# Eight-core cross-attention and FFN kernel: the order of the first layer's beginning

## The chip, the cores and the metric

The kernel runs on the 8 cores of one Trainium2 chip. Each core writes the output of 4 of the 32 batches, but the first layer is computed by every core for all 32 batches, because the quantised FFN behind it needs the largest magnitude over the whole tensor. The cores exchange nothing. The metric is the device time in microseconds of the slowest core, the median of several runs.

## The reference

Two layers are applied to x of 32 batches x 128 tokens x 128 features, with a context tensor of the same shape:

```
x = x + xattn0(layernorm(x), ctx, ctx)      # 16 heads of 8, q/k/v/o biases
x = x + ffn0(layernorm(x))                  # int8 fake-quantised SwiGLU, inner 352; scales need max|.| over all tokens
x = x + xattn1(layernorm(x), ctx, ctx)      # masked
x = x + moe1(layernorm(x))                  # 16 experts, top 4, plus a shared expert
```

Attention is `softmax(q k^T / sqrt(8)) v` per head, projected by Wo.

## The kernel before

One instruction stream is written by hand for each engine: TensorE (PE), VectorE (DVE), ScalarE (ACT), GpSimd (POOL) and the SyncE DMA queue (SP). Each stream is a loop over steps `s`, and the streams meet only at semaphores. In layer 0 `s` runs from `START = -12` to `LAST = 38`. Step `s` makes the scores of batch `s`, their row maxima, the transposed scores and exponentials of batch `s - 3`, the product with the values of batch `s - 4`, and the output projection, residual and output statistics of batches `s - 5` and `s - 6`. Four batches are a chunk `c`; keys, values, transposed x and queries of a chunk (the four "pieces" of `PIECES`) are made ahead of it, at steps `4c-5` to `4c-2`, and for chunk 0 at steps -9 to -6.

What the change touches, by engine, in the order in which each engine runs it:

- SP: before the loop all eight chunks of x are loaded (L337 to L339), with the first two chunks of the context between them. In the loop come, for chunk 0, the store of the keys to a scratch in DRAM (`store_k`, s = -4), the load back in the layout for the transposed scores (`load_k`, s = -2), the same for the queries (`store_q`, s = -1; `load_q`, s = 0), then the keys of chunk 1 (s = 0), context chunk 2 and the row of maxima of batch 0 (`store_maxima`, s = 1, L333), and so on.
- DVE: `stats_in` and `moments_in` (L751, L755) take the layernorm statistics of batch `b` at the step in `stats_step`: `b - 12` for the first ten batches, `b - 11` after that. In every step the order is: `normalise` (L781, L783), first half of the maxima (L793), residual (L801), input statistics, output statistics, second half of the maxima, the moments, then `spread_k` (L772, four products in f16 that put one head's keys each into KD, at s = 3 for chunk 1 and s = 4c-4 from chunk 2 on), `make_low` (L762), and `chunk_max` (L814).
- POOL: `normalise_in(c)` (L385 to L393) stands at position 4c-8 of its loop and waits for the moments of the chunk's last batch; `add_bias(c)` (L413) stands at 4c-2; `normalise_out(c)` (also L385 to L393) at 4c+10; loading and splitting of the expert weights (L430, L431, L421, L423) at 4, 12, 20 and 7, 15, 23. POOL has few waits and so runs from one to the next. Ahead of the loop `prepare_pool` clears tiles and sets a row of KP[0] and KP[1] (L961, L966); at s = -3 the second query tile is cleared (L437).
- PE: idle products `warm(n)` (L947) before the first real product, and `WARM_FILL = 3` of them twice in each of the steps 0 to 2. `turn_biases` (L583, L584) at s = 2 puts the two output biases through Wo.
- ACT: the first query tile is cleared at s = -5 (L719); at s = 2 the biases are copied (L736) and the clip factors exponentiated.

Of the kernel before, what the change touches and what calls it, by code (L numbers as in the profile page):

```python
# [36 lines left out]
CB = 4  # L37
CT = CB * S
NC = B // CB
# [10 lines left out]
MROW = 3 * R  # L50
# [5 lines left out]
MSCALE = 1024.0  # L56
# [22 lines left out]
def build(nc, x, ctxT, w, consts, outT):  # L79
    ds = bass.ds  # L80
    with ExitStack() as top:
# [6 lines left out]
        X = sb("X", [P, B, D])  # L88
# [30 lines left out]
        KP = [KPB[:, u] for u in range(2)]  # L119
# [54 lines left out]
        WEIGHTS_FROM = B - 1  # L174
        LEAD = 11
        WARM_START, WARM_FILL, WARM_FFN, WARM_DOWN, WARM_L1, WARM_MOE = 10, 3, 5, 7, 9, 5
        WARM_AFTER_DOWN, WARM_STEP = 11, 1

        def layer(L):
# [5 lines left out]
            first = L == 0  # L185
# [20 lines left out]
            for b in range(nb if first else 0):  # L206
                stats_step.setdefault(b - (12 if b < 2 * CB + 2 else LEAD), []).append(b)
            LAST = nb + TL + 3

            def max_bank(b, half):  # L210
# [18 lines left out]
            with ExitStack() as own:  # L229
# [48 lines left out]
                with nc.Block() as block:  # L278
                    @block.sync
                    def _(sp):  # L280
                        def load_ctx(c):
# [4 lines left out]
                            sp.dma_start(CX[:, c % 2, :], ctxT[:, col * CT:(col + 1) * CT]).then_inc(cx_in[c % 2], 16)  # L286

                        def store(c, piece, stores, done):

                            if first:  # L290
                                sp.wait_ge(kept, order[c, piece] + 1)
                            else:
                                sp.wait_ge(kept, 4)
                            for n, (dst, src) in enumerate(stores):
                                if n == len(stores) - 1:
                                    if first:
                                        sp.wait_ge(low, low_order[c, piece] + 1)
                                    else:
                                        sp.wait_ge(low, 2)
                                sp.dma_start(dst, src).then_inc(done, 16)  # L300
# [35 lines left out]
                        if first:  # L336
                            for n in range(NC):  # L337
                                sp.dma_start(X[:, CB * n:CB * (n + 1), :],
                                             x[CB * n:CB * (n + 1)].rearrange("b s d -> s b d")).then_inc(x_in[n], 16)  # L339
                                if n < 2:  # L340
                                    load_ctx(n)
                        for s in range(START, LAST):
# [15 lines left out]
                            if alive(s - 1):  # L358
                                store_maxima(s - 1)
                            if first and 0 <= s - 8 < len(ffn_loads):  # L360
                                dst, src = ffn_loads[s - 8]
                                sp.dma_start(dst, src).then_inc(ffn_in, 16)
# [7 lines left out]
                    def _(pool):  # L370
# [62 lines left out]
                        if first:  # L433
                            prepare_pool(pool, root)
                            for s in range(START, LAST + 3):
                                if s == -3:
                                    nc.gpsimd.memset(QDW[:, 1, :], 0.0).then_inc(zeroed[1], 1)  # L437
                                for c in range(chunks):
# [17 lines left out]
                    def _(pe):  # L456
# [147 lines left out]
                        for s in range(START, LAST):  # L604
                            t_, o = s - TL, s - TL - 1
                            if alive(s):
                                scores(s, 0)
                            if first and 0 <= s < TL:
                                warm(WARM_FILL)
# [22 lines left out]
                            if first and s == LAST - 1:  # L632
# [4 lines left out]
                                ffn_weights_tensor(pe)  # L637
                            if first and s == 2:
                                turn_biases()
# [8 lines left out]
                    def _(act):  # L648
# [67 lines left out]
                        for s in range(START, LAST):  # L716
                            t_, o = s - TL, s - TL - 1
                            if first and s == -5:
                                nc.scalar.activation(QDW[:, 0, :], onesf[:, 0:1].to_broadcast([P, NG * HG * CT // 2]),  # L719
                                                     ACT.Copy, scale=0.0).then_inc(zeroed[0], 1)  # L720
# [11 lines left out]
                            for c, p in at_step.get(s, []):  # L732
                                keep_piece(c, p)
                            if first and s == 2:
                                act.wait_ge(biases_mm, 1)
                                nc.scalar.copy(BO[:, :, :], bank[7][:, 0:2 * D]).then_inc(biases_made, 1)  # L736
                                act.wait_ge(clips_in, 16 * len(clip_loads))
                                nc.scalar.activation(SIG[:, :], clips[:, :], ACT.Exp, scale=-1.0).then_inc(expd, 1)
# [8 lines left out]
                    def _(dve):  # L747
# [88 lines left out]
                        for s in range(START, LAST):  # L836
# [32 lines left out]
                            if first:  # L869
# [3 lines left out]
                                for c in range(chunks - 1):  # L873
                                    if s == 4 * c + CB + TL + 6:
                                        chunk_max(c)
                        if first:
                            for weight_step in weight_steps[2 * (LAST - WEIGHTS_FROM):]:
                                weight_step()
                            for c in range(chunks - 1):
                                if 4 * c + CB + TL + 6 >= LAST:  # L880
                                    chunk_max(c)
# [73 lines left out]
        def prepare_pool(pool, root):  # L955
# [8 lines left out]
            own_power(pool, root)  # L964
            pool.wait_ge(root, 2)
            nc.gpsimd.memset(KP[1][MROW:MROW + 1, :, :], MSCALE).then_inc(rows_set[1], 1)  # L966
            pool.wait_ge(rows_set[1], 1)

# [697 lines left out]
```

## Time and profile before

| | |
|---|---|
| median of 3 runs | 322.47 us (322.45 to 323.55) |
| the profiled execution | 325.86 us |
| span of its slowest core | 323.4 us (all cores: 317.4 to 323.4) |
| PE / DVE / ACT / POOL busy on the slowest core | 84% / 74% / 59% / 45% |
| mean granted TensorE clock of the cores | 0.905 to 0.936 |

All durations below come from the one profiled execution, which took 325.86 us against a median of 322.47 us without the profiler; its span is 2.5 us shorter than its time. Layer 0 fills the stretch from about 20 to 182 us, the FFN follows to about 230 us, then layer 1 and the experts. A busy share over the whole span says little here: which wait ends last has to be read stage by stage.

### The profile page before, as it was taken

To read this page: it belongs to the slowest core of one execution; us is meant where nothing else is said; L and a number is where in the kernel's file an instruction comes from. 1 tells how busy PE (TensorE), PEld (TensorE's weight loads), DVE (VectorE), ACT (ScalarE), POOL (GpSimd) and SP (SyncE) were. 2 spreads that over 40 slices of the span, in tenths; PEclk is the share of its full clock that TensorE was granted. 3 is DMA by queue.
4 is the path that set the end of the run, shared out by engine and by line. 5 is a ranking of instruction groups with operands and counts; after the bars stand their busy time and mean duration, and the time that the engine had idled before them with its cause. 6 is when DMAs were issued, how large, how long until landed. Compare 5 with 4: busy or idle time off the path is not lost. (4 is left out here: it accounts for less than half of the span.)

```text
span 323.3 us, 6654 instructions; the slowest of 8 cores (317.4 to 323.4 us)
## 1 busy us (share of the span) xinstructions
PE 272.7 (84%) x2276; PEld 153.6 (48%) x2276; DVE 240.6 (74%) x573; ACT 190.5 (59%) x395; POOL 144.4 (45%) x193
## 2 busy tenths in 40 slices
PE   5797799999999999999979659673899966799995
PEld 4464365655556465555545444222842543344431
DVE  0897888989999898888997846997577243865453
ACT  1262477787777777777778348992025743364442
POOL 8366564881898449751225103643410001044462
PEclk9599789999999999999999756998799995998887
DMA  7946517525563346415101000000011000000000
GB/s 152 250 143 178 150 35 237 156 76 167 158 189 99 105 128 206 132 35 151 48 4 51 3 0 0 0 2 2 0 50 50 3 2 0 0 2 0 0 2 32
DMA packets 24419, 24.24 MB, mean 75 GB/s; under 512 B 3665, under 2 KB 22418, under 8 KB 24002
## 3 DMA queue, kind: packets, MB, share of 16 engines
q1 hardware_dynamic: 23280, 19.62, 22.1%
q0 software_dynamic: 528, 3.34, 2.9%
q10 hardware_dynamic: 578, 0.86, 0.9%
q8 instruction: 18, 0.29, 0.4%
q14 instruction: 15, 0.12, 0.1%
HBM read 16.33 MB, written 7.34 MB: 73 GB/s over the span
## 5 line engine op out<-in xcount | busy, mean ns | idle before, releaser
L793 DVE TENSOR_REDUCE M<-PS 128x8 f32<-128x1024 f32 x72 | 87.4, 1219 | 7.6 <-PE PS L507 5.7
L682 ACT ACTIVATE PT<-PS 128x512 f32<-128x512 f32 x144 | 82.6, 602 | 13.8 <-PE PS L526 13.1
L526 PE MATMUL PS<-QDW,KPB 97*128 97x512 f16 x144 | 55.0, 391 | 2.8 <-DMA QDW<-MT 2.1
L550 PE MATMUL PS<-PT,VR 128*25 128x128 f32 x1152 | 39.4, 278 | 0.0
L550 PEld LDWEIGHTS PS<-PT,VR 128*25 128x25 f32 x1152 | 29.3, 104 | 6.9 <-issue 3.4
L507 PE MATMUL PS<-KD,HL 32*128 32x512 f16 x144 | 28.7, 390 | 3.9 <-DVE KD L772 2.1
L1397 POOL TENSOR_TENSOR HLE<-HE,HH 128x512 f16<-128x512 f32 x15 | 17.3, 1155 | 32.7 <-ACT HH L1484 32.6
L693 ACT COPY OT<-PS 128x256 f32<-128x256 f32 x36 | 13.4, 372 | 23.8 <-PE PS L550 23.8
L385 POOL TENSOR_TENSOR NWT<-MV,CONST 128x4 f32<-128x4 f32 x14 | 2.8, 201 | 53.3 <-DVE MV L755 27.3
L526 PEld LDWEIGHTS PS<-QDW,KPB 97*128 97x128 f16 x144 | 13.3, 97 | 26.2 <-issue 16.0
L947 PE MATMUL PS<-onesf 128*128 128x128 f32 x132 | 23.5, 333 | 1.8 <-DVE onesf L935 1.1
L147 POOL TENSOR_TENSOR RSTD<-VAR,CONST 128x4 f32<-128x4 f32 x4 | 4.1, 1020 | 43.1 <-DVE VAR L136 43.1
L947 PEld LDWEIGHTS PS<-onesf 128*128 128x128 f32 x132 | 20.5, 237 | 4.3 <-issue 3.1
L1547 DVE TENSOR_TENSOR HE<-HU,PS 128x512 f32<-128x512 f32 x16 | 10.9, 687 | 15.0 <-POOL HLE L1397 10.7
L666 ACT ACTIVATE HL<-PS,packed 128x512 f16<-128x512 f32 x17 | 11.7, 686 | 15.0 <-PE PS L476 10.4
L1484 ACT CAST HH<-HE 128x512 f16<-128x512 f32 x17 | 10.5, 618 | 15.6 <-DVE HE L1547 15.6
L762 DVE SCALAR_TENSOR_TENSOR HL<-PS,packed,HL 128x512 f16<-128x512 f32 x17 | 12.7, 748 | 7.3 <-ACT HL L666 7.3
L781 DVE RECIPROCAL REC<-PS 128x16 f32<-128x16 f32 x36 | 9.0, 250 | 11.9 <-PE PS L562 11.8
L507 PEld LDWEIGHTS PS<-KD,HL 32*128 32x128 f16 x144 | 6.9, 91 | 21.6 <-issue 12.0
L1325 ACT ACTIVATE SL<-PS,SWX 128x512 f32<-128x512 f32 (+1 forms) x24 | 16.5, 746 | 0.3 <-PE PS L1277 0.2
L1277 PE MATMUL PS<-XQ,WGT 128*128 128x512 bf16 (+1 forms) x24 | 10.7, 445 | 6.2 <-ACT XQ L1316 3.2
L1403 PE MATMUL PS<-XHR,experts_hi 128*128 128x512 f16 x34 | 14.4, 424 | 1.5 <-DVE XLR L1558 1.4
(221 smaller groups left out, 611.8 us busy)
## 6 DMA issues: line engine op xcount, KB each, us to landing
k_scratch<-HL SPq DMA_DIRECT2D x27, 128.0 KB, 2.7
KPB<-k_scratch SPq DMA_DIRECT2D x9, 384.0 KB
q_scratch<-HL SPq DMA_DIRECT2D x27, 128.0 KB, 2.9
QDW<-q_scratch SPq DMA_DIRECT2D x36, 96.0 KB
w_raw<-in_w POOLq DMA_DIRECT2D x3, 1024.0 KB, 6.0
CX<-in_ctxT SPq DMA_DIRECT2D x9, 256.0 KB, 3.3
X<-in_x SPq DMA_DIRECT2D x8, 256.0 KB, 7.8
packed<-in_packed ACTq DMA_DIRECT2D x1, 581.0 KB
```

The source lines that it names most:

```text
L507: ins = nc.tensor.matmul(bank[at + k], HL[rows, u, q_hi, tok], KD[rows, u, :, tok], start=first, stop=True, tile_position=(rows.start, 0))
L526: nc.tensor.matmul(bank[2 + g % 2], KP[u][0:MROW + 1, g, tok], QD[u][0:MROW + 1, g, :, tok], start=first, stop=True).then_inc(st_mm, 1)
L550: ins = nc.tensor.matmul(bank[4][32 * c:32 * c + VS, half * S:(half + 1) * S], values[:, start:start + VS], PT[:, b % 2, n // HG, n % HG * ...
L666: ins = nc.scalar.activation(HL[:, u, part, :], src, ACT.Identity, bias=bqk[:, weights, bias:bias + 1])
L682: nc.scalar.activation(PT[:, b % 2, g, :], bank[2 + g % 2], ACT.Exp, scale=SCALE).then_inc(exped, 1)
L693: nc.scalar.copy(OT[:, b % 2, :], bank[4][:, 0:2 * S]).then_inc(ot_kept, 1)
L762: nc.vector.scalar_tensor_tensor(HL[:, u, part + 1, :], piece_bank(c, p), bqk[:, weights, bias:bias + 1], HL[:, u, part, :], ALU.add, ALU. ...
L793: nc.vector.tensor_reduce(M[:, b % 2, 2 * HG * half:2 * HG * (half + 1)], PS[:, at:at + 1024].rearrange("p (h t) -> p h t", t=S), AX.X, AL ...
L947: nc.tensor.matmul(bank[7][:, 3 * P:4 * P], onesf[:, :], onesf[:, :], start=True, stop=True)
L1325: nc.scalar.activation(SL[0:rows, m % RING, :], bank[m % 2][0:rows, :], ACT.Silu, scale=SWX[0:rows, i:i + 1]).then_inc(silu, 1)
L1397: return engine.tensor_tensor(HL[:, j % SLOTS, :], HE[:, j % SLOTS, :], HH[:, j % SLOTS, :], ALU.subtract)
L1403: nc.tensor.matmul(out, weights[0][:, e, :], hi, start=first, stop=False, skip_group_check=True)
```

## The change

Eight edits, all in layer 0 or just before it:

1. SP loads only chunks 0 and 1 of x ahead of the loop; chunks 2 to 7 are loaded at steps -4, -1, 0, 1, 2 and 3, behind the stores and loads of those steps.
2. The input statistics of batch `b` are taken at step `max(b - 9, 0)` from batch 8 on.
3. `chunk_max(c)` moves from step 4c+13 to 4c+14.
4. 26 idle products instead of 10 at the start.
5. `turn_biases` moves on PE from step 2 to step -6 (behind the product of the first queries), its copy on ACT from step 2 to step -5.
6. PE waits at step 0, behind the first scores, for the copied biases.
7. ACT clears the first query tile at step START instead of -5.
8. POOL sets the row of KP[1] at step -3, behind `normalise_in(1)` and ahead of clearing the second query tile, instead of in `prepare_pool`.

```diff
-        LEAD = 11
-        WARM_START, WARM_FILL, WARM_FFN, WARM_DOWN, WARM_L1, WARM_MOE = 10, 3, 5, 7, 9, 5
+        LEAD = 9
+        WARM_START, WARM_FILL, WARM_FFN, WARM_DOWN, WARM_L1, WARM_MOE = 26, 3, 5, 7, 9, 5
...
-                stats_step.setdefault(b - (12 if b < 2 * CB + 2 else LEAD), []).append(b)
+                stats_step.setdefault(b - 12 if b < 2 * CB else max(b - LEAD, 0), []).append(b)
             LAST = nb + TL + 3
+
+            X_AT = (-4, -1, 0, 1, 2, 3)
...
+                        def load_x(n):
+                            sp.dma_start(X[:, CB * n:CB * (n + 1), :],
+                                         x[CB * n:CB * (n + 1)].rearrange("b s d -> s b d")).then_inc(x_in[n], 16)
...
                         if first:
-                            for n in range(NC):
-                                sp.dma_start(X[:, CB * n:CB * (n + 1), :],
-                                             x[CB * n:CB * (n + 1)].rearrange("b s d -> s b d")).then_inc(x_in[n], 16)
-                                if n < 2:
-                                    load_ctx(n)
+                            for n in range(2):
+                                load_x(n)
+                                load_ctx(n)
...
                             if alive(s - 1):
                                 store_maxima(s - 1)
+                            if first and s in X_AT:
+                                load_x(2 + X_AT.index(s))
...
                                 if s == -3:
+                                    pool.wait_ge(xn0, 2)
+                                    nc.gpsimd.memset(KP[1][MROW:MROW + 1, :, :], MSCALE).then_inc(rows_set[1], 1)
+                                    pool.wait_ge(rows_set[1], 1)
                                     nc.gpsimd.memset(QDW[:, 1, :], 0.0).then_inc(zeroed[1], 1)
...
                                 scores(s, 0)
+                            if first and s == 0:
+
+                                pe.wait_ge(biases_made, 1)
                             if first and 0 <= s < TL:
                                 warm(WARM_FILL)
...
-                            if first and s == 2:
+                            if first and s == -6:
                                 turn_biases()
...
-                            if first and s == -5:
+                            if first and s == START:
                                 nc.scalar.activation(QDW[:, 0, :], onesf[:, 0:1].to_broadcast([P, NG * HG * CT // 2]),
...
-                            if first and s == 2:
+                            if first and s == -5:
                                 act.wait_ge(biases_mm, 1)
...
-                                    if s == 4 * c + CB + TL + 6:
+                                    if s == 4 * c + CB + TL + 7:
                                         chunk_max(c)
...
             own_power(pool, root)
-            pool.wait_ge(root, 2)
-            nc.gpsimd.memset(KP[1][MROW:MROW + 1, :, :], MSCALE).then_inc(rows_set[1], 1)
-            pool.wait_ge(rows_set[1], 1)
```

## Rows read from the trace of the kernel before

**Rows 1.** Timeline: start, duration, engine, line, operation; the FFN's first row, cores 1, 7.

```profile
186.45 0.16 DVE L1164 TENSOR_REDUCE AMX<-CMX 128x1 f32<-128x8 f32 x1 [0.32 <-PEq L278]
190.86 0.16 DVE L1164 TENSOR_REDUCE AMX<-CMX 128x1 f32<-128x8 f32 x1 [0.32 <-PEq L278]
```

**Rows 2.** Timeline of core 1: maxima of batches 9 to 15, spread of the keys, chunk maximum.

```profile
60.59 1.21 DVE L793 TENSOR_REDUCE M<-PS 128x8 f32<-128x1024 f32 x1
66.44 1.23 DVE L793 TENSOR_REDUCE M<-PS 128x8 f32<-128x1024 f32 x1 [0.37 <-PE PS L507]
69.50 1.21 DVE L793 TENSOR_REDUCE M<-PS 128x8 f32<-128x1024 f32 x1
77.58 1.11 DVE L772 TENSOR_SCALAR KD<-HL,packed 128x512 f16<-128x512 f16 x4
79.10 1.21 DVE L793 TENSOR_REDUCE M<-PS 128x8 f32<-128x1024 f32 x1
82.26 0.66 DVE L814 TENSOR_REDUCE CMX<-XOWN 128x1 f32<-128x512 f32 x1
88.24 1.21 DVE L793 TENSOR_REDUCE M<-PS 128x8 f32<-128x1024 f32 x1
```

**Rows 3.** Timeline of core 1: POOL's chain behind batch 23's moments, and a DMA issue.

```profile
82.62 0.62 POOL L430 DMA_DIRECT2D w_raw<-in_w  x1
95.03 1.23 DVE L793 TENSOR_REDUCE M<-PS 128x8 f32<-128x1024 f32 x1
96.51 0.20 POOL L385 TENSOR_TENSOR NWT<-MV,CONST 128x4 f32<-128x4 f32 x1 [0.17 <-DVE MV L755]
101.39 0.20 POOL L385 TENSOR_TENSOR NWT<-MV,CONST 128x4 f32<-128x4 f32 x1
104.14 1.04 POOL L392 TENSOR_TENSOR X<-X,MV 128x512 f32<-128x512 f32 x1
106.26 1.26 POOL L413 TENSOR_TENSOR X<-X,BO 128x512 f32<-128x512 f32 x1
```

**Rows 4.** Timeline of core 7, steps 3 to 5: a spread that meets POOL's work.

```profile
34.04 3.54 DVE L772 TENSOR_SCALAR KD<-HL,packed 128x512 f16<-128x512 f16 x4
35.86 1.31 POOL L413 TENSOR_TENSOR X<-X,BO 128x512 f32<-128x512 f32 x1
38.45 1.22 DVE L793 TENSOR_REDUCE M<-PS 128x8 f32<-128x1024 f32 x1 [0.20 <-PE PS L507]
45.28 1.21 DVE L793 TENSOR_REDUCE M<-PS 128x8 f32<-128x1024 f32 x1
```

**Rows 5.** Timeline of core 7 from the start to step 3.

```profile
1.13 4.63 PE L947 MATMUL PS<-onesf 128*128 128x128 f32 x20 [1.13 <-DVE onesf L935]
8.31 0.29 DVE L751 BATCH_NORM_STATS2 STATS<-X 128x6 f32<-128x128 f32 x1 [6.86 <-DMA X<-in_x]
12.10 1.89 DVE L823 TENSOR_SCALAR XN<-X,MEAN,RSTD 128x128 f32<-128x128 f32 x4
17.60 0.94 PE L947 MATMUL PS<-onesf 128*128 128x128 f32 x6
26.79 1.02 PE L483 MATMUL PS<-XNT,packed 128*128 128x512 f32 x2
29.32 0.37 ACT L736 COPY BO<-PS 128x256 f32<-128x256 f32 x1 [0.78 <-PE PS L584]
31.01 1.01 PE L526 MATMUL PS<-QDW,KPB 97*128 97x512 f16 x2 [1.51 <-DMA QDW<-MT]
```

**Rows 6.** Timeline of core 1: first statistics, maxima of batch 5, an undisturbed normalisation.

```profile
8.76 0.29 DVE L751 BATCH_NORM_STATS2 STATS<-X 128x6 f32<-128x128 f32 x1 [7.30 <-DMA X<-in_x]
42.08 1.22 DVE L793 TENSOR_REDUCE M<-PS 128x8 f32<-128x1024 f32 x1
184.30 1.11 DVE L889 TENSOR_SCALAR X<-X,MEAN,RSTD 128x128 f32<-128x128 f32 x4
```

**Rows 7.** The page's DMA issues: count, KB each, median us to landing.

```profile
X<-in_x SPq DMA_DIRECT2D x8, 256.0 KB, 7.8
```

More of the change, by code:

```diff
@@ L879, in _ @@
                             for c in range(chunks - 1):
-                                if 4 * c + CB + TL + 6 >= LAST:
+                                if 4 * c + CB + TL + 7 >= LAST:
                                     chunk_max(c)
```

## The prediction

> **What bounds the kernel now.** I read three views: the timeline of the beginning on a core whose granted clock stayed high (core 7), the timeline of one period of four batches in the middle of layer 0 (core 1), and the first row of the FFN on both.
>
> The last shows what a gain at the start is worth. The maxima of batch 5 start at 42.08 on core 1 and 45.28 on core 7 [rows 4, 6], the FFN's first reduction at 186.45 and 190.86 [rows 1]: 144.4 and 145.6 later. Whatever moves batch 5 moves the end of layer 0 by as much. It also shows the converse: whatever a period of the middle gains or loses goes to the end one to one.
>
> In the middle VectorE sets the pace. Between the second maxima of a batch and the first of the next, VectorE rows stand without a gap: the spread of the keys at 77.58 (1.11 long), then, behind the normalisation, the maxima at 79.10 [rows 2]. The transpose of the maxima and the product with the values wait on TensorE for that normalisation, so a delay of it does not let TensorE catch up. From the first to the second maxima TensorE rules (0.37 of waiting at 66.44), and VectorE's statistics have room there.
>
> In the beginning the chain is: x lands (8.31 on core 7, 8.76 on core 1 [rows 5, 6]), statistics, normalisation, transposed x, queries, first scores, then three steps filled with idle products. On core 7 the fill starts at 17.60 and the first transposed scores at 31.01, of which 1.51 is a wait for the row of maxima that SP had queued late [rows 5]. Then the spread of chunk 1's keys takes 3.54 instead of 1.11, because POOL's products of 1.04, 1.04 and 1.31 lie over it, and batch 4 follows at 38.45 [rows 4].
>
> **The beginning, on core 7.** The row of KP[1] is no longer set while x is normalised: 1.89 becomes 1.11, the undisturbed row for four such products [rows 5, 6], so -0.78 for the queries. Turning the biases now stands between the queries and the first scores. At step 2 the copy of the biases starts 29.32 - 26.79 = 2.5 behind the queries' product and takes 0.37 [rows 5]. The first scores need the queries' own copy anyway, 1.9 behind their product, so 0.6 goes to them and, with the copy and the new wait, 0.95 in all to the fill. That eats the -0.78 and leaves the fill within 0.2 of 17.60. What the move gives is at step 2: 1.15 less on TensorE there, of which VectorE leaves 0.36, because it makes the queries' low part first. Batch 3's maxima start at 29.25 instead of 29.61.
>
> Clearing the first query tile early takes 3.6 off ScalarE where SP waited for it. It is hidden before the first keys arrive at 9.1; uncovered it would cost up to 3.6, but nothing is queued behind it by then. The row of maxima then leaves SP about 1.2 earlier in spite of two loads of x (0.5 each to issue) put ahead of it, and 256 KB more in the queue. I take the 1.51 wait as gone; it costs 0 to 1.5, where the nearest rows are this wait and none on core 1. Second maxima of batch 3: 31.0 instead of 32.8.
>
> The spread of chunk 1 is then due at 32.2. POOL: its normalisation of chunk 1 starts 0.78 earlier (18.0), takes 4.88 [rows 3], then 1.80 for the row of KP[1], 3.52 for clearing the tile, 1.26 for the bias, so chunk 2 starts at 29.5 and its large products lie at 32.3 to 34.4, with the next bias to 35.7. The spread meets them as before and ends near 36.0 instead of 37.6. Batch 4: 36.9 instead of 38.45. Batch 5 follows 4.7 later where the clock stays high (on core 7 it took 6.8 [rows 4]): 41.6, a gain of 3.7.
>
> That is 33.3 behind the landing of x. Before, it is 33.3 on core 1 (42.08 - 8.76) and 37.0 on core 7, the lowest and the highest of eight, whose mean is 35.1. On core 1, where the spread did not meet POOL, nothing is left to gain. Three cores have x before 7.1; there the 26 idle products end after the keys' operands are in. Ten take 4.63 (0.23 a pass) at the low level and three take 0.94 (0.157) at the high one [rows 5]; 52 passes end at 9.5 to 13, and I take 10.4. That holds these three back by 0.6 to 1.5. Over eight cores the gain is 1.5. I take -1.5; bounds +1.5 (products cold to the end, and the 2.4 of meeting POOL new on every core) and -3.7 (core 7's gain everywhere).
>
> Loads of x behind the keys: chunk 2 leaves SP near 14.6 and is needed at the statistics of batch 8, near 20. With the page's 7.8 to landing [rows 7] it would come at 22.4 and hold step 0 by 2.4; but those 7.8 were behind megabytes of other x. I take 0, and keep 2.4. The later chunks have three steps and more.
>
> **The middle: later statistics.** With statistics two steps later, POOL's normalisation of chunk c no longer starts with the step that also spreads keys, but at step 4c-6. From then POOL runs through: normalise in, normalise out, bias. Before, the next spread came 18.5 later. Now it comes two steps later, just when these are at work.
>
> From the rows: POOL starts 1.48 behind the second maxima (95.03, 96.51), needs 4.88 to the next normalisation (101.39), whose first large product comes 2.75 later and runs 1.04, a second as long, then the bias for 1.26 from 4.87 [rows 3]. Two DMA issues stand in between for chunks 5 and 7, one of 0.62 [rows 3] and a like one, 1.16 together.
>
> - Chunk 4: second maxima of batch 10 at 66.44, spread at 77.58, 11.14 later [rows 2]. POOL's bias then lies at 77.67 to 78.93. One product slips by, one waits for it: +0.9.
> - Chunk 5: the spread comes at 11.14 + 0.57 (the chunk maximum, below) = 11.7; POOL's second large product lies at 11.4 to 12.4, its bias at 12.4 to 13.65. Two waits: +1.5.
> - Chunk 6, without the issues: the bias at 11.2 to 12.5: +0.6. Chunk 7 as chunk 5: +1.5.
>
> That one product slips between two of POOL's is read from core 7: 3.54 long, ending 0.4 behind the bias's end at 37.17 [rows 4]. The sum is +4.5, all in the gapless part. Bounds 0 (none meets) and 4 x 2.4 = 9.6 (each as on core 7). I take 4.5. The statistics themselves cost nothing to 0.5, as they lie in VectorE's free part.
>
> By the Trainium skill, page "SBUF — State Buffer", section "Who interferes with whom", one of the two engines holds the shared port pair for its whole instruction, and the order of issue decides who waits. If the queued products of the spread then kept the pair, only the first would wait: 0.1 + 0.7 + 0.8 + 0.7 = 2.3 instead of 4.5, and the sum would be 325.0. Core 7's row speaks for the alternation.
>
> **The chunk maximum.** It moves from a step 1 mod 4 to one 2 mod 4. Before it exists, batches 9 to 11 take 69.50 - 60.59 = 8.91; with it, batches 13 to 15 take 88.24 - 79.10 = 9.14 [rows 2]: of 0.66 only 0.23 shows, since the wait of 0.37 [rows 2] disappears. At its new place it stands behind the low part of the queries and ahead of the normalisation, without a gap: 0.57. The wait comes back. +0.34 for each of five chunks inside the steady part, +1.7. Bounds -1.2 (free at the new place) and +2.9.
>
> **The sum.** -1.5 + 4.5 + 1.7 = +4.7. Against the profiled execution's 325.86 (span 323.4) that is 330.6, against the median 322.47, made without the profiler and 3.4 lower, 327.2.
>
> **The rivals.**
>
> - Faster. The beginning is all that counts: the meetings with POOL are taken up by VectorE's later waits for ScalarE (about 1.4 a period), and the chunk maximum with them. For it: a period has such waits. Against it: they hang on TensorE's order behind the first maxima, not on time. Then -1.5, or -2.0 where the 1.4 also swallows part of step 3: 320.7. Decides: whether the periods of batches 8 to 24 stay 18.5 to 18.7.
> - No change within 0.5%: only half the meetings happen and the beginning gains 2.7 instead of 1.5 (hot fill, spread of chunk 1 free): -2.7 + 2.3 + 0.9 = +0.5, 323.0.
> - Much slower: x or the split of the weights comes in the way. POOL's first cast now starts near 60, just behind the spread at 59.1; if the weights land 1 earlier, it and the 4.3 product behind it lie over the spread of chunk 3: +5.5 on such a core, 332.
> - The start doesn't change at all, as the clock falls in the wait at step 3 to 4: 328.7; it is held in the first case's range.
>
> **How the numbers follow.** What a measurement of this kernel can tell from no change is about 0.5%, 1.6 us. Chances: forecast 0.52 (its own range 324.5 to 330), faster 0.27, no change 0.13, much slower 0.08. Eight in ten lies in 319.0 to 332.0. Faster 0.27, same 0.13, slower 0.60.
>
> **What would show it.** Right: L772 at batches 12, 16, 20 and 24 longer than 1.11, with POOL's L392 to L413 over it; periods above 19 from batch 12 to 24; L814 at its new place with no idle behind; L823 at 1.1; no wait of the first L526 for the row of maxima; batch 5 near 33.3 behind x. Wrong: L772 at 1.11 there, periods unchanged, or batch 5 earlier than 32 behind x on most cores (then the beginning gives more than I count); a VectorE wait for x at step 0.

## The result and the profile after

The changed kernel takes 346.96 us in the median against 323.01 for the kernel before in the same comparison, a ratio of 1.0712 with an interval of 1.0671 to 1.0752. The forecast of 327.2, range 319.0 to 332.0, had the direction and missed the size: +24 instead of +4.7. The profiled execution took 346.08; the span of its slowest core (4) was 344.3, where the slowest core before (1) had 323.4. Every kernel here has some slow executions, in which four cores are longer at a lower clock (two of these four, 347.18 and 360.3), and the ratios compare the others.

The page of that core, with busy time, mean duration in ns, and idle time with what ended it:

```profile
span 344.3 us, 6713 instructions; the slowest of 8 cores (332.5 to 344.3 us)
PE 271.5 (79%) x2303; PEld 156.0 (45%) x2308; DVE 253.9 (74%) x573; ACT 190.1 (55%) x395; POOL 144.5 (42%) x193
...
L805 DVE TENSOR_REDUCE M<-PS 128x8 f32<-128x1024 f32 x72 | 87.4, 1218 | 15.4 <-PE PS L516 13.9
...
L535 PE MATMUL PS<-QDW,KPB 97*128 97x512 f16 x144 | 56.5, 402 | 10.1 <-DMA QDW<-MT 9.2
...
L784 DVE TENSOR_SCALAR KD<-HL,packed 128x512 f16<-128x512 f16 x36 | 26.5, 798 | 0.0
```

Two lines stand out. The 36 products of the key spread (L784, before L772) have a mean of 798 ns, where in an undisturbed group of four (1.11 long) each takes 278 [rows 2]. And the transposed scores (L535) waited 9.2 for rows of maxima from the DMA.

The FFN's first row, before at 186.45 on core 1 and 190.86 on core 7 [rows 1], is now at 205.57 on core 1, and on core 4:

```profile
213.32 0.16 DVE L1173 TENSOR_REDUCE AMX<-CMX 128x1 f32<-128x8 f32 x1 [0.32 <-PEq L280]
```

Behind it nothing got longer: 131 to the end on core 4, where before it was 130 to 137 by core. So all of it lies in layer 0. I read the start of the first maxima of a batch on all cores and took the mean of the eight cores. The first column is the start of batch 5's maxima, the last that of batch 31's, the others are the time from one batch's to another's:

```
                  to 5   5-12  12-16  16-20  20-24  24-28  28-31   batch 31
before           42.68  32.41  18.75  19.16  18.70  18.67  12.42     162.79
after            43.07  33.23  20.09  25.01  19.70  26.66  12.68     180.45
split_waits      42.86  33.17  20.51  21.82  19.73  21.47  12.69     172.25
x_later          41.85  32.81  20.11  23.04  19.70  24.27  12.68     174.46
before_lead9     43.43  33.85  20.42  22.97  19.77  23.72  12.42     176.58
stats_early      42.87  32.37  19.10  19.30  19.10  19.34  12.67     164.75
combined         42.19  32.84  18.76  18.74  18.67  18.84  12.41     162.45
start_only       42.35  32.44  18.76  18.88  18.68  18.81  12.42     162.34
before_warm26    43.02  32.48  18.74  18.97  18.68  18.82  12.41     163.12
before_row_first 41.38  32.72  18.74  18.94  18.69  18.67  12.41     161.56
before_max7      41.63  32.56  19.10  19.10  19.10  19.07  12.68     163.24
```

Of +17.7 in the mean, 16 to 20 and 24 to 28 have 13.8. The first column scatters by about 1 where nothing was changed: `before` and `before_max7` are the same up to step 12 and differ by 1.05 at batch 5, and `before_row_first` gave 41.38 in one profiled execution and 40.45 in another. Core 4 has +27.9 (160.54 to 188.42): +4.5 up to batch 5, +9.8 and +9.7 in those two stretches.

**Where the 9.8 of core 4 arise.** Timeline of core 4 in step 16, rows of POOL, VectorE and TensorE in order of time (start, duration):

```profile
99.15 1.22 DVE L805 TENSOR_REDUCE M<-PS 128x8 f32<-128x1024 f32 x1
...
100.90 1.04 POOL L398 TENSOR_TENSOR X<-X,MV 128x512 f32<-128x512 f32 x1
102.02 1.04 POOL L399 TENSOR_TENSOR X<-X,NWT 128x512 f32<-128x512 f32 x1
102.31 8.55 DVE L784 TENSOR_SCALAR KD<-HL,packed 128x512 f16<-128x512 f16 x4
103.01 1.32 POOL L419 TENSOR_TENSOR X<-X,BO 128x512 f32<-128x512 f32 x1
104.28 2.06 POOL L427 CAST experts_hi<-w_raw 128x2176 f16<-128x2176 f32 x1
106.42 4.30 POOL L429 TENSOR_TENSOR experts_lo<-w_raw,experts_hi 128x2176 f16<-128x2176 f32 x1
...
111.50 0.37 PE L545 MATMUL PS<-packed,M 128*16 128x128 f32 x1 [7.55 <-DVE OQ L795]
```

The spread's four products met four instructions of POOL without a gap: the second product of the normalisation, the bias, the cast of the expert weights and the product behind it. The spread ends at 110.86, 0.14 behind POOL's last (110.72). TensorE then had waited 7.55 for the normalisation that stands behind the spread on VectorE. Before the change, too, the split of the weights stood right behind the bias, but it ended just as the spread began (same core and step):

```profile
90.86 4.33 POOL L423 TENSOR_TENSOR experts_lo<-w_raw,experts_hi 128x2176 f16<-128x2176 f32 x1
95.17 1.11 DVE L772 TENSOR_SCALAR KD<-HL,packed 128x512 f16<-128x512 f16 x4
```

On core 0 of the changed kernel in step 24 the weights came later, and the spread got by before the cast:

```profile
145.31 1.04 POOL L399 TENSOR_TENSOR X<-X,NWT 128x512 f32<-128x512 f32 x1
145.52 2.79 DVE L784 TENSOR_SCALAR KD<-HL,packed 128x512 f16<-128x512 f16 x4
146.31 1.32 POOL L419 TENSOR_TENSOR X<-X,BO 128x512 f32<-128x512 f32 x1
149.46 2.00 POOL L427 CAST experts_hi<-w_raw 128x2176 f16<-128x2176 f32 x1 [1.83 <-DMA w_raw<-in_sw]
```

What decides is whether the weights (1088 KB) have landed when the bias ends. Where the cast follows at once, the spread takes 8.6: on cores 0, 4 and 7 in step 16, on six cores in step 24. On cores 3 and 5 in step 16 the cast began 0.1 to 0.3 late, the third product got by, only the fourth met the cast, and the spread took 4.4. Where the cast began later still, it took 2.7 to 2.8.

**What follows the spread.** Core 4 and core 6, time by stretch, with the granted clock as the third number from the end (from one batch's first maxima to the next's: batches 16, 17 and 18 on core 4, 16 and 17 on core 6):

```profile
99.15:111.27 12.12, 4.57 (x54) 3.08 (x54) 12.03 (x14) 4.13 (x9) 10.94 (x11) 0.79 0.53 174
111.27:117.12 5.85, 5.62 (x48) 3.50 (x49) 3.65 (x10) 2.58 (x6) 0.00 (x0) 0.57 0.02 4
117.12:122.80 5.68, 4.98 (x52) 2.62 (x50) 4.91 (x13) 4.61 (x10) 1.81 (x5) 1.00 0.17 49
```

```profile
95.53:101.83 6.30, 4.54 (x54) 3.06 (x54) 6.20 (x14) 4.13 (x9) 5.32 (x10) 1.00 0.90 248
101.83:105.50 3.67, 3.42 (x47) 2.25 (x48) 3.57 (x10) 2.12 (x6) 3.59 (x2) 1.00 0.52 163
```

After the wait on core 4 the granted clock was 0.57 for one step (1 is 2.4 GHz, 0.5 is 1.2, so mostly the lower level), and step 17 took 5.85. On core 6, with a spread of 2.7 and the clock at 1.00, it took 3.67; before the change it took 4.22 on all cores, with the chunk maximum in it. Seven of eight cores had 5.1 to 6.1 there, at a granted clock of 0.50 to 0.67. It doesn't take a long spread: cores 1 and 2 had one of 2.7 in step 16, like core 6, and then 0.67. In step 24 TensorE waited 1.72 behind a spread of 2.8 on core 0 and on core 2, and step 25 had 1.00 on core 0 and 0.50 on core 2; what decides there isn't shown. In the kernel before and in stats_early below, with spreads of 1.1 to 2.5, every step from 12 to 27 had 1.00. This second price, 1.4 to 2.4 a time, comes on top of the spread.

**The beginning.** Timeline of core 4, rows of SP, TensorE and VectorE (L339, before L333, issues a row of maxima; L291 loads x):

```profile
25.33 0.60 SPq L291 DMA_DIRECT2D X<-in_x  x1
25.98 0.55 SPq L288 DMA_DIRECT2D CX<-in_ctxT  x1
26.57 0.59 SPq L339 DMA_DIRECT2D QDW<-MT  x1
27.20 0.58 SPq L291 DMA_DIRECT2D X<-in_x  x1
27.88 0.45 SPq L323 DMA_DIRECT2D KPB<-k_scratch  x1
...
28.33 1.22 DVE L805 TENSOR_REDUCE M<-PS 128x8 f32<-128x1024 f32 x1
...
35.11 1.01 PE L535 MATMUL PS<-QDW,KPB 97*128 97x512 f16 x2 [7.89 <-DMA QDW<-MT]
...
38.15 1.11 DVE L784 TENSOR_SCALAR KD<-HL,packed 128x512 f16<-128x512 f16 x4
40.55 1.22 DVE L805 TENSOR_REDUCE M<-PS 128x8 f32<-128x1024 f32 x1
```

Batch 3 starts at 28.33, before at 31.53 on this core; over eight cores 28.04 instead of 31.20, a gain of 3.2. Then the first transposed scores wait for the row of maxima, 3.9 to 7.9 by core, where it was 0 to 2.1 before ([rows 5]: 1.51). The row left SP at 26.57 and was there at 35. Batch 4 is at 38.10 in the mean, before at 37.39: the gain is gone, and 0.7 more.

### The profile page after: what moved, and what is told of

It is laid out like the page before. It is cut to its first block and busy times, and to the rows that moved or that the text cites. A ratio compares the mean times of both kernels' runs of the same rounds, so it can differ in the third digit from the quotient of the medians.

```text
span 344.3 us, 6713 instructions; the slowest of 8 cores (332.5 to 344.3 us)
## 1 busy us (share of the span) xinstructions
PE 271.5 (79%) x2303; PEld 156.0 (45%) x2308; DVE 253.9 (74%) x573; ACT 190.1 (55%) x395; POOL 144.5 (42%) x193
## 5 line engine op out<-in xcount | busy, mean ns | idle before, releaser
L535 PE MATMUL PS<-QDW,KPB 97*128 97x512 f16 x144 | 56.5, 402 | 10.1 <-DMA QDW<-MT 9.2
L559 PE MATMUL PS<-PT,VR 128*25 128x128 f32 x1152 | 40.4, 283 | 0.0
L1406 POOL TENSOR_TENSOR HLE<-HE,HH 128x512 f16<-128x512 f32 x15 | 17.3, 1155 | 29.9 <-ACT HH L1493 28.8
L545 PE MATMUL PS<-packed,M 128*16 128x128 f32 x36 | 10.3, 285 | 24.8 <-DVE OQ L795 24.5
L959 PE MATMUL PS<-onesf 128*128 128x128 f32 x164 | 28.0, 330 | 2.3 <-DVE onesf L947 1.1
L535 PEld LDWEIGHTS PS<-QDW,KPB 97*128 97x128 f16 x144 | 13.6, 98 | 33.7 <-issue 24.3
L959 PEld LDWEIGHTS PS<-onesf 128*128 128x128 f32 x164 | 25.0, 236 | 4.9 <-issue 3.1
L784 DVE TENSOR_SCALAR KD<-HL,packed 128x512 f16<-128x512 f16 x36 | 26.5, 798 | 0.0
L700 ACT ACTIVATE MT<-PS 16x128 f16<-16x128 f32 x36 | 9.3, 260 | 28.4 <-PE PS L545 25.7
L545 PEld LDWEIGHTS PS<-packed,M 128*16 128x16 f32 x36 | 3.2, 90 | 31.1 <-issue 30.8
```

The lines of the kernel that those rows point to most:

```text
L535: nc.tensor.matmul(bank[2 + g % 2], KP[u][0:MROW + 1, g, tok], QD[u][0:MROW + 1, g, :, tok], start=first, stop=True).then_inc(st_mm, 1)
L545: nc.tensor.transpose(bank[6][0:H, 0:S], M[:, b % 2, :], identf).then_inc(m_turned, 1)
L559: ins = nc.tensor.matmul(bank[4][32 * c:32 * c + VS, half * S:(half + 1) * S], values[:, start:start + VS], PT[:, b % 2, n // HG, n % HG * ...
L784: ins = nc.vector.tensor_scalar(KD[:, u, h, :], HL[:, u, k_hi, :], head_mask[:, h:h + 1], None, ALU.mult)
L959: nc.tensor.matmul(bank[7][:, 3 * P:4 * P], onesf[:, :], onesf[:, :], start=True, stop=True)
L1406: return engine.tensor_tensor(HL[:, j % SLOTS, :], HE[:, j % SLOTS, :], HH[:, j % SLOTS, :], ALU.subtract)
```

## The experiments

For the middle, theory A is that the key spread meets POOL because the statistics are later, theory B that the later x, the chunk maximum or the new start carry the loss. For the start the question is whether loads of x or SP's order hold the row of maxima. Each run has its own names for the two sides.

**split_waits.**

```diff
                         def split_weights(n):
+                            pool.wait_ge(spread, 4 + 2 * n)
                             pool.wait_ge(w_in, 32 * (n + 1))
```

> The changed kernel with one wait more: POOL begins a split of the expert weights (a cast of 2.06 and a product of 4.30) only when VectorE's key spread of that step is done. Theory A: the spreads of 8.6 (batch 16 on cores 0, 4, 7, batch 24 on six cores) become 2.3 to 2.8, as on the cores where the weights landed too late for a meeting; the slowest cores had two of them: -11 to -12, about 335. Theory B (the spread is long because bias and products meet it, the split only adds what would wait anyway, or the later split holds POOL's next normalisation): within 2 of 347.

Measured: 334.03, ratio to the kernel before 1.0319 (1.0265 to 1.0373). The same step on core 0:

```profile
97.04 1.04 POOL L399 TENSOR_TENSOR X<-X,NWT 128x512 f32<-128x512 f32 x1
97.33 2.70 DVE L785 TENSOR_SCALAR KD<-HL,packed 128x512 f16<-128x512 f16 x4
98.04 1.31 POOL L419 TENSOR_TENSOR X<-X,BO 128x512 f32<-128x512 f32 x1
100.10 2.00 POOL L428 CAST experts_hi<-w_raw 128x2176 f16<-128x2176 f32 x1 [0.74 <-DVE KD L785]
102.17 4.32 POOL L430 TENSOR_TENSOR experts_lo<-w_raw,experts_hi 128x2176 f16<-128x2176 f32 x1
```

The cast waits, the spread takes 2.70, and 13 of the 24 are back. The split over the spread was more than half of the loss. The price of the low clock shows here by itself, as every core had a spread of 2.7 in step 16: in step 17 cores 2, 3 and 4 had a clock of 1.00 and took 3.67, the other five had 0.64 to 0.67 and took 5.0 to 5.2. POOL can afford the wait: its next work is not before 109.

**x_later.**

```diff
-            X_AT = (-4, -1, 0, 1, 2, 3)
+            X_AT = (-4, -1, 3, 4, 5, 6)
```

> The changed kernel with the loads of x for chunks 4 to 7 at steps 3 to 6 instead of 0 to 3, so that chunk 4's 256 KB no longer stand ahead of the first row of maxima in SP's queue nor chunks 5 and 6 around the second. Theory A: the wait of the first transposed scores for that row (3.9 to 7.9) falls below 1.5, batch 4 comes 2 to 4 earlier, of which a meeting of the spread of chunk 1's keys with POOL (2.4) takes a part; the middle stays: about 344. Theory B (the context chunk, the key load and the stores in the queue hold the row, x does not): 347, the wait stays above 3.

Measured: 342.83 in the median of four; the profiled execution took 336.14, the other three 342.7 to 343.0, so the size of the gain (4 or 10) is unclear. In the profiled one the waits for the row are 1.6 to 4.3 where there is one (none on core 3) instead of 3.9 to 7.9, batch 4 is at 36.16 instead of 38.10, batch 5 at 41.85 instead of 43.07. Both theories had a part: the x loads made about half of the wait, the rest stays. The profiled execution gained in the middle too, as three cores had a spread of 8.6 in step 24 where six had it before this edit: there it depends on when the weights land.

**before_lead9.**

```diff
-        LEAD = 11
+        LEAD = 9
...
-                stats_step.setdefault(b - (12 if b < 2 * CB + 2 else LEAD), []).append(b)
+                stats_step.setdefault(b - 12 if b < 2 * CB else max(b - LEAD, 0), []).append(b)
```

> The kernel before with one edit alone: statistics from batch 8 on two steps later (LEAD 9, none before step 0). Theory A: the meetings of the key spread with POOL come with it, +15.5 from batch 8 to batch 28 (17.3 less the chunk maximum's 1.7): about 338. Theory B (the statistics alone cost nothing, the loss needs the later x or the new start): within 3 of 323.

Measured: 338.50, ratio 1.0443 (1.0365 to 1.0522), +15.1. The later statistics alone, which issue nothing new, carry about two thirds of the loss. But no spread takes 8.6 here. Core 4, step 16:

```profile
98.53 1.04 POOL L392 TENSOR_TENSOR X<-X,MV 128x512 f32<-128x512 f32 x1
99.33 4.79 DVE L772 TENSOR_SCALAR KD<-HL,packed 128x512 f16<-128x512 f16 x4
99.65 1.04 POOL L393 TENSOR_TENSOR X<-X,NWT 128x512 f32<-128x512 f32 x1
100.65 1.31 POOL L413 TENSOR_TENSOR X<-X,BO 128x512 f32<-128x512 f32 x1
101.91 2.06 POOL L421 CAST experts_hi<-w_raw 128x2176 f16<-128x2176 f32 x1
104.04 4.30 POOL L423 TENSOR_TENSOR experts_lo<-w_raw,experts_hi 128x2176 f16<-128x2176 f32 x1
```

The spread begins 0.3 ahead of POOL's second product of the normalisation, not 0.3 behind it as in the changed kernel. Its four products meet both products, the bias and the cast, and are done when the 4.30 starts: 4.8 (four cores in step 16, six in step 24; the step takes 8.4 instead of 12.1). In the changed kernel the chunk maximum in step 14 stands between POOL's start and the spread and delays the spread by that 0.6, and so the fourth product meets the 4.30. By these two traces the 8.6 takes both edits; no run has these two alone.

**stats_early.**

```diff
-                stats_step.setdefault(b - 12 if b < 2 * CB else max(b - LEAD, 0), []).append(b)
+                stats_step.setdefault(b - 12 if b < 2 * CB else (b - 8) // 2 if b < 13 else b - 11, []).append(b)
```

> The changed kernel with the statistics early again: batches 8 and 9 at step 0, 10 and 11 at step 1, 12 at step 2, and from 13 on at step b-11 as before the change. Theory A (the loss behind batch 8 is POOL's queue lying over the key spreads, and TensorE's low clock after the long ones): the spreads of batches 16, 20 and 24 are 1.11 again, no step 17 or 25 above 4.3, and of the 17.3 lost behind batch 8 the chunk maximum's 1.9 and a fifth of the rest stay: 325 to 328. Theory B (later x or the new start carries it): above 338.

Measured: 326.29, ratio 1.0069 (1.003 to 1.0108). Core 4, step 16:

```profile
92.33 1.28 POOL L419 TENSOR_TENSOR X<-X,BO 128x512 f32<-128x512 f32 x1
94.05 2.00 POOL L427 CAST experts_hi<-w_raw 128x2176 f16<-128x2176 f32 x1 [0.43 <-DMA w_raw<-in_sw]
96.12 4.33 POOL L429 TENSOR_TENSOR experts_lo<-w_raw,experts_hi 128x2176 f16<-128x2176 f32 x1
...
97.09 1.21 DVE L805 TENSOR_REDUCE M<-PS 128x8 f32<-128x1024 f32 x1
...
100.25 1.14 DVE L784 TENSOR_SCALAR KD<-HL,packed 128x512 f16<-128x512 f16 x4
```

POOL's bias and cast now lie a step ahead, its product ends at 100.45, just as the spread begins: 1.14. Step 17 takes 3.67 on every core, at a granted clock of 1.00. On the other cores the spread of step 16 took 1.1 to 2.2. With this one line changed, 21 of the 24 are gone. (The line can't simply give back b - 11 from batch 12 on and leave 8 to 11 at steps 0 to 2: batch 12 would come in step 1, ahead of batch 11 in step 2, and its moments would wait for statistics that VectorE takes only behind them. That form, `stats_b11`, gave no time.) The experiments from both sides agree, and theory B falls for the middle as far as the statistics alone go; the chunk maximum has a part in the 8.6, as before_lead9 shows.

**before_max7.** The chunk maximum alone, one step later (`CB + TL + 6` becomes `+ 7`).

> The kernel before with the chunk maximum one step later, nothing else. The prediction's term: +0.34 for each of five chunks in the steady part, +1.7 (323.0 to 324.7). The traces of the two kernels say 0.37 a period. Rival: it is free there, since the change's other delays made the gap in which 0.37 shows: 323.0.

Measured: 324.55, ratio 1.0046 (1.0006 to 1.0086). Timeline of core 4 around step 14:

```profile
84.35 1.23 DVE L793 TENSOR_REDUCE M<-PS 128x8 f32<-128x1024 f32 x1 [0.38 <-PE PS L507]
...
86.92 0.67 DVE L814 TENSOR_REDUCE CMX<-XOWN 128x1 f32<-128x512 f32 x1
```

The wait of 0.38 is back, the maximum shows in full: steps 13 and 14 take 3.67 and 5.83 instead of 4.22 and 4.92, +0.36 a period; from batch 5 to 31 it is +1.5 (121.6 against 120.1).

**before_warm26.** `WARM_START` 26 instead of 10, nothing else.

> The kernel before with 26 idle products at the beginning instead of 10, nothing else. Theory A (the idle products bring the clock to its high level before the first transposes, which is most of the 3.1 that the first maxima gained): first maxima 2 or more earlier where the clock was low (cores 0, 3 to 5 had 0.5 up to 14), end 321 to 323. Theory B (they hold the chain back where x is early, as the prediction had it): first maxima 0 to 1 later, 323 to 324.

Measured: 323.99, ratio 1.0014 (0.998 to 1.0048). First maxima at 18.65 in the mean instead of 19.68, batch 3 at 29.36 instead of 31.20, batch 5 at 43.02 instead of 42.68. The idle products bring batch 3 forward by 1.8, and nothing of it shows at batch 5. The clock isn't safe with them: cores 4 and 6 had 0.50 from 15 to 20, the other six 1.00.

**start_only.** Of the change only the new start (26 idle products, KP[1]'s row behind the normalisation, the first query tile cleared at once, biases turned at step -6 and copied at -5); x up front, statistics and maximum as before.

> The kernel before with the new start alone: 26 idle products, the row of KP[1] set behind the normalisation, the first query tile cleared at the beginning, the biases turned ahead of the scores; all of x loaded up front and the statistics and the chunk maximum as before. Theory A: the first maxima come about 3 earlier, since TensorE's clock is high when the first keys come, and with no load of x ahead of the row of maxima it stays so to batch 3; then the key spread of chunk 1 meets POOL on more cores (up to 2.4): 320.5 to 322. Theory B (the earlier x of chunks 0 and 1, which the later loads allow, brought the 3.1): 323, first maxima as before.

Measured: 323.47, ratio 0.9982 (0.9953 to 1.0012). Batch 3 at 29.30, batch 5 at 42.35: of 1.9 there remain 0.3, less than the scatter. The first transposed scores waited up to 3.6 for the row.

**combined.** stats_early, x_later and the chunk maximum back at its place, together.

> The changed kernel with three things mended: statistics as in the run with early statistics, the loads of x for chunks 4 to 7 at steps 3 to 6, the chunk maximum back at its place of before. What is left of the change is its start. Theory A: the first three steps keep their 3.1, the row of maxima no longer waits (+0.7 at batch 5 becomes -1 to -2), nothing is lost behind batch 8: 321 to 322, at or below the kernel before (323.0). Theory B (chunk maximum costs nothing, x's place is what matters at the start only): same as early statistics within 1.

Measured: 324.29, ratio 1.0015 (0.9982 to 1.0049). Every stretch behind batch 12 is that of before; the extra 24 are accounted for. The start is not worth anything at the end. Core 2 shows one reason, the wait for the row; TensorE and SP:

```profile
30.53 1.01 PE L535 MATMUL PS<-QDW,KPB 97*128 97x512 f16 x2 [3.31 <-DMA QDW<-MT]
...
23.27 1.57 SPq L334 DMA_DIRECT2D QDW<-q_scratch  x4
24.88 1.81 SPq L306 DMA_DIRECT2D k_scratch<-HL  x3
26.74 0.60 SPq L288 DMA_DIRECT2D CX<-in_ctxT  x1
27.39 0.57 SPq L339 DMA_DIRECT2D QDW<-MT  x1
```

ScalarE had the row ready at 22.25; SP waits until 23.27 for the stored queries, and two other entries stand ahead of the row.

**before_row_first, start_row_first, combined_row_first.** The first row of maxima right behind the loads of the first queries:

```diff
                                     if s == 4 * c:
                                         load_q(c)
+                                        if c == 0:
+                                            store_maxima(0)
...
-                            if alive(s - 1):
+                            if alive(s - 1) and not (first and s == 1):
                                 store_maxima(s - 1)
```

> The kernel before; SP issues the first row of maxima right behind the load of the first queries, ahead of the stores of chunk 1's keys and of the context chunk. Theory A (SP's queue holds the row: it is ready before SP has the loads of the queries out, and 1.8 + 0.6 of issues stand between): the row leaves 2.4 earlier, the wait of the first transposed scores (0 to 1.5 before) is gone, batch 5 up to 1.5 earlier on the cores that had it: 322 to 323. Theory B (the keys of chunk 1, stored 0.6 later, or the key spread's meeting with POOL set batch 4): no change at batch 5.

> The new start (26 idle products, later row of KP[1], early clearing, early biases; x up front) with the row of maxima ahead as in the other run. Theory A: the new start's 1.9 at batch 3 was lost again to the wait for this row; with the row 2.4 earlier 1.5 to 2 of it reach batch 5 and the end: 320.5 to 321.5, faster than both kernels. Theory B (the low clock behind step 3, or the meeting with POOL at chunk 1's key spread, takes it): 323 as without.

> The combined kernel (the changed kernel with early statistics, x of chunks 4 to 7 at steps 3 to 6, chunk maximum at its old place) with the row of maxima ahead. Theory A as for the other two: wait of 3.3 for the row down to about 1, batch 5 at about 40.5 instead of 42.2, 321 to 322.5. Theory B (the row is held by the 256 KB of chunk 3's x and by the keys' loads in flight, not by its place in SP's order): 324 as without.

Measured: before_row_first 322.38, ratio 0.9967 (0.9925 to 1.0009), with batch 5 at 41.38 (before 42.68, before_max7 41.63); start_row_first 322.44, 0.9974 (0.9932 to 1.0016), batch 5 at 42.19; combined_row_first 323.61, 1.0009 (0.9965 to 1.0053), batch 5 at 42.50. SP on core 4 of the first:

```profile
23.24 1.58 SPq L328 DMA_DIRECT2D QDW<-q_scratch  x4
24.86 0.58 SPq L333 DMA_DIRECT2D QDW<-MT  x1
25.48 2.15 SPq L300 DMA_DIRECT2D k_scratch<-HL  x3
```

The wait for the row is gone on all cores of before_row_first and at most 1.1 in the other two, as theory A had it. With the new start that brings no more than without it. Three cores of start_row_first (1, 4 and 6) have batch 3 only at 32.5 to 33.5, the others at 27.1 to 28.7, and the slowest core counts. Those three had a granted clock of 0.50 from 15 to 20 in spite of the 26 idle products, the other five 1.00; TensorE had waited 1.4 to 2.2 for the normalisation before it fell.

**row_first_again.** The same kernel as before_row_first.

> The same kernel as the one before with its first row of maxima ahead in SP's queue, timed again, as its 0.9967 had an interval of 0.9925 to 1.0009. Theory A (batch 5 is 1.3 earlier in the mean of the cores, and this reaches the end): 0.994 to 0.998. Theory B (the slowest core is set by how late its x lands and by its clock in the first steps, which the row does not touch): 0.999 to 1.001.

Measured: 320.75, ratio 0.9889 (0.984 to 0.9938). The two timings give 0.3% and 1.1%; the second is beyond its uncertainty, the first isn't. It is the one version here that may beat the kernel before; by how much stays open, and with batch 5 at 41.38 and 40.45 in two executions of it the starts alone don't tell.

## Why the prediction was wrong

- **Late statistics bring POOL's chain over the key spread (right).** before_lead9 and stats_early show it from the two sides.
- **The size of the four meetings (right but for the step below).** Without the split on them, the spreads in steps 12, 16, 20 and 24 take 2.12, 2.70, 1.70 and 2.76 on core 0 of split_waits, so 1.0, 1.6, 0.6 and 1.65 over 1.11: about 4.8. The prediction had 0.9, 1.5, 0.6, 1.5: 4.5.
- **Chunk 5, "Two waits: +1.5", and "Chunk 7 as chunk 5" (the step that failed).** The prediction followed POOL's queue to the bias and stopped there. Right behind the bias stands the split of the weights, 2.0 and 4.3 long with no gap, so a product of the spread had to wait for each. The term for these two is 7.4 to 7.5 each where the weights have landed, not 1.5. The prediction had even counted the 0.57 by which the chunk maximum delays the spread, and it is this shift that brings the fourth product onto the 4.30 (4.8 without it, 8.6 with it). It knew the pair, as the rival "much slower" had it over chunk 3's spread at +5.5 with a chance of 0.08 (327.2 and 5.5 make 332.7, where it wrote 332), but asked only for an earlier landing there. It didn't ask where the split goes when the chain in front of it moves by two steps: to chunks 5 and 7. The bound of 9.6 (four times 2.4) was short for the same reason: 2.4 was the price of a meeting with short products.
- **The clock behind a spread (missed).** A delay of VectorE was priced at its own length. In the step behind it the granted clock was 0.50 to 0.67 on seven of eight cores, which costs 1.4 to 2.4 more. It explains why split_waits keeps +2.7 between batches 16 and 20, where spread and maximum make 2.0: the cores with 1.00 in step 17 take 20.7 to 21.1 for the four steps, the others 22.1 to 23.7. In steps 12 to 27 the low clock came only with a spread of 2.3 or more or in the two steps behind it, but not with every one; what decides is open.
- **The port (right).** Core 4's row of 8.55 consists of products of 0.89, 1.36, 2.08 and 4.45, each ending 0.14 to 0.16 behind one of POOL's four instructions: one product of the spread between each two of POOL's. Had the spread kept the ports once it had them, the row would have been 0.75 for the first wait (102.31 to 103.06) and 1.11 for itself. So the reading taken from rows, the alternation, held. The 325.0 that the prediction worked out beside it did not come. The Trainium skill, page "SBUF — State Buffer", section "Who interferes with whom", has it that the one that issues first holds the shared pair for its whole instruction, while the other blocks fully. Here the trace agrees, instruction by instruction: the spread's fourth product was stretched to 4.45, beside POOL's 4.30.
- **The beginning, -1.5 (wrong in sum).** Measured +0.4 at batch 5; the three executions with this start (after, split_waits, stats_early) lie at 42.9 to 43.1, the two with the old one (before, before_max7) at 42.7 and 41.6, so the 1.5 isn't there. "I take the 1.51 wait as gone" failed. On the prediction's core 7 the row did leave SP earlier (26.66 instead of 27.52, for 1.2 forecast), but it was needed earlier too and took 4.8 to land, and the wait was 5.10; on core 4 it took 8.4, against a median of 2.1 for such rows before. Each load of x was counted as 0.5 to issue, and what it has in flight was named but not priced. x_later and the row's place in SP's order each take a part of it. Another error went the other way: the 26 idle products were seen as a delay of up to 1.5. They end at 8.7 to 10.0, near the 10.4 forecast, but then the granted clock is 1.00 on all eight cores from 5 to 20, where before seven had 0.50 to 0.61 in some 5 us of it, and batch 3 came 3.2 earlier. That isn't safe: in six of the other kernels with 26 products one to three cores had 0.50 to 0.61 from 15 to 20. Undisturbed, the normalisation took 1.11 (was 1.89), as said. The meeting in step 3 didn't take place on core 4, as the wait for the row pushed the spread behind POOL's work.
- **Later loads of x as such (right).** One wait of VectorE for chunk 2, 0.39 on core 2.
- **The chunk maximum, +1.7 (right by itself).** Measured +1.5 alone, through the wait of 0.37 that comes back. But it doesn't simply add: from batch 5 to 31 before_max7 loses 1.5, before_lead9 13.0, the changed kernel 17.3. The 2.7 more fit the shift that lets the spread meet the 4.30, though the weights land differently in each execution, so the size is rough.
- **Missed too:** one more wait for a row of maxima, in step 10, behind the 1088 KB of weights (2.0 on core 1, that step 8.73 instead of 5.24); such longer steps 10 on four cores make the +0.8 between 5 and 12, and before_lead9 has them too. Why it comes with later statistics wasn't isolated.

## What to carry to other kernels

When a chain on a slow side engine moves, follow its queue past the last instruction you care about to the first gap: what can meet the critical engine is the whole run without a gap, and the longest instruction that it meets sets the price. Two small delays that are cheap alone can bring that instruction on. A side job with slack (here the split) is best told to wait for the critical engine's step, as split_waits did for one line. At the start of a kernel, a few microseconds won ahead of a DMA whose place in the queue is fixed are only waited away. Moving the DMA first was worth 0.3% here in one timing and 1.1% in another.

## What the runs showed of the hardware

A VectorE fp16 product of 0.28 was stretched to 4.45 by one instruction of POOL on 2176 fp32 columns, while TensorE stood still (changed kernel, core 4). A row of 4 KB, issued with 256 KB loads around it, took 8.4 from issue to landing, against a median of 2.1 before on that core. With 52 passes of idle products the granted clock stayed at 1.00 from 5 to 25 us on all eight cores of the changed kernel and on six of before_warm26, with 20 passes on one of eight. In the same step and behind the same wait of TensorE (1.72) it stayed at 1.00 on one core and was 0.50 on another.
